# An MLP and adapter layer on eight cores: 38 of the 43 gate pairs by Strassen's seven products, with |s| turned pair by pair

### What does this kernel compute?

```python
xn = _layernorm(x, axis=-1)                       # x: 2 x 4096 x 4096
x = x + _L0_attn_ref(xn, w_gate, w_up, w_down) + _L0_ffn_ref(xn, ...)

def _L0_attn_ref(x, w_gate, w_up, w_down):        # I = 11008, H = 4096
    s = silu(einsum('bsh,ih->bsi', x, w_gate))
    _, idx = top_k(-abs(s), int(0.5 * I))         # the smaller half of |s| of a token
    s = s with those entries set to 0
    s = s * einsum('bsh,ih->bsi', x, w_up)
    return einsum('bsi,hi->bsh', s, w_down)

def _L0_ffn_ref(x, W_base, b_base, W_gate, W_thr, b_thr, A_w, B_w):   # E = 8, R = 16
    base = einsum('bsd,od->bso', x, W_base) + b_base
    gate = softmax(xf @ W_gate.T); thr = sigmoid(xf @ W_thr + b_thr) * 0.125
    w = relu(gate - thr), normalized over the experts
    h = einsum('nd,erd->ner', xf, A_w)
    return base + einsum('ner,ne,eor->no', h, w, B_w) * 2
```

### What was edited?

Only the i-tiles of five pairs (FT) are now computed in the plain way; the other 38 pairs become groups of kind "g" ahead of the base product in the loop of seven products. For each such pair VectorE makes the weight sums and collects the products in fp32, ScalarE takes silu of the collected blocks into a pair buffer, and `take_pair` takes the maxima, turns the pair and, for every fourth pair, takes |s|. The five plain pairs are read back from DRAM and turned beside these. The head's matmuls stand right behind the first nine plain tiles; the sums of the activations are made during those tiles; the bisecting begins behind the last gate pair. Ten instead of eleven masked pairs go back over DRAM during the up product, so 24 instead of 23 are left for the down stage.

```diff
-EV = ([(q, 0) for q in range(NF)] + [(q, 1) for q in range(NF)]
-      + [(q, h) for q in range(NF, IT) for h in range(2)])
+FT = [0, NP, 1, NP + 1, 2, NP + 2, 3, NP + 3, 4, NP + 4]
+NPL = len(FT) // 2
+
+EV = [(q, 0) for q in range(NF)] + [(q, 1) for q in range(NF)] + [(NF, 0), (NF, 1)]
...
-HE = NEV - 40
-
-
-NGI = 2 * IT
+HE = 2 * NF
+
+
+NGI = 2 * len(FT)
...
-G_U = NQ
-NG = NQ + NP
+G_B = NP - NPL
+G_U = G_B + NQ
+NG = G_U + NP
+
+
+
+TP = []
+for _g in range(G_B):
+    TP.append((_g, _g + NPL, False))
+    if _g % 2 == 1 and _g // 2 < NPL:
+        TP.append((_g, _g // 2, True))
+NTG = (len(TP) + 3) // 4
+TGK = [2 * min(4, NP - 4 * n) for n in range(NTG)]
 
 
 def kind(g):
-    return "b" if g < G_U else "u"
+    return "g" if g < G_B else "b" if g < G_U else "u"
...
 P_OWN = NP - NRES
-NRM = 11
+NRM = 10
...
-for _u in range(P_OWN - 2, NP):
-    JOBS += [("r", _u - P_OWN + 2)] + ([("o", _u)] if _u >= P_OWN else [])
+for _u in range(P_OWN - 1, NP):
+    JOBS += [("r", _u - P_OWN + 1)] + ([("o", _u)] if _u >= P_OWN else [])
...
-CNT_AT = list(range(2, 18)) + list(range(20, 36))
-TH_G = NQ + 31
+CNT_AT = [G_B + i for i in list(range(3, 19)) + list(range(21, 37))]
+TH_G = G_U + 32
...
-    gw_off = ([R0 + 32768 + 4096 * i for i in range(5)]
-              + [16384 * 6 + 4096 * i for i in range(4)]
+    gw_off = ([16384 * 6 + 4096 * i for i in range(4)]
               + [16384 * 5 + 4096 * i for i in range(4)]
+              + [R0 + 32768 + 4096 * i for i in range(5)]
               + [RAW0 + 4096 * i for i in range(3)]
               + [TS0 + 4096 * i for i in range(2)])
     gw = [at(f"gw{i}", o, 2048, F16) for i, o in enumerate(gw_off)]
     assert len(gw) == NFI
...
-    tb = [at("tb0", 16384 * 5, 8192, F16), at("tb1", 16384 * 6, 8192, F16),
-          at("tb2", TS0, 4096, F16), at("tb3", CO0 + 4096, 2048, F16),
-          at("tb4", 0, 3072, F16)]
-    sl = at("sl", 8192, 3 * TOK, F16)
+    tb = [at(f"tb{i}", R0 + 16384 * i, 8192, F16) for i in range(2)]
+    sst = [at(f"sst{i}", R0 + 32768 + 4096 * i, 2048, F16) for i in range(2)]
+    sl = at("sl", R0 + 40960, 2048, F16)
...
-    hdw = at("hdw", 16384 * 2, KT * 137, F16)
-    h32 = at("h32", 16384 * 3, TOK, F32)
-    h16 = at("h16", 16384 * 3 + 4096, TOK, F16)
+    hdw = at("hdw", 0, KT * 137, F16)
+    h32 = at("h32", R0 + 40960, TOK, F32)
+    h16 = at("h16", R0 + 45056, TOK, F16)
...
+            for e, (ft, h) in enumerate(EV):
+                p, r = FT[ft] % NP, FT[ft] // NP
                 c = r * TOK + h * 512
                 i = e % NSTG
                 sync.wait_ge(aEV, e + 1)
                 sync.dma_start(out=s_h[p, :, c:c + 512], in_=ss[i][:, :]).then_inc(dSS[i], 16)
...
-                while nt < len(TURNS) and turn_at(nt) <= e:
+            nt = 0
+            for g in range(G_B):
+                while 4 * (nt + 1) <= len(TP) and TP[4 * nt + 3][0] < g:
                     store_turn(nt)
                     nt += 1
-            assert nt == len(TURNS)
+                sync.wait_ge(aSI, 4 * (g + 1))
+                sync.dma_start(out=s_h[g + NPL, :, :], in_=sst[g % 2][:, :]
+                               ).then_inc(dS2[g % 2], 16)
+                if g % 2 == 1 and g // 2 < NPL:
+                    if g == 1:
+                        for j in range(NSTG):
+                            sync.wait_ge(dSS[j], 16 * n_stg(NEV, j))
+                        sync.wait_ge(vHT, 1)
+                    else:
+                        sync.wait_ge(vSL, g // 2)
+                    sync.dma_start(out=sl[:, :], in_=s_h[g // 2, :, :]).then_inc(dSL, 16)
+            while nt < NTG:
+                store_turn(nt)
+                nt += 1
...
-            for i in range(NSTG):
-                sync.wait_ge(dSS[i], 16 * n_stg(NEV, i))
-            for b in range(5):
-                sync.wait_ge(dTS[b], 64 * len([t for t in TURNS if t[0] == b]))
-            sync.wait_ge(pHD, NM)
-            sync.wait_ge(pG, NEV)
+            for i in range(2):
+                sync.wait_ge(dS2[i], 16 * (G_B // 2))
+                sync.wait_ge(dTS[i], 64 * len(range(i, NTG, 2)))
             sync.wait_ge(pMT, 1)
-            sync.wait_ge(vX6, 1)
             for p in range(2):
                 ld_sel(selA, TA[0], p).then_inc(dSLA[p], 16)
-                sync.wait_ge(pCH, 3 + 2 * p)
+                sync.wait_ge(pCH, 4 * G_B + 5 + 2 * p)
             for p in range(2):
                 ld_sel(selD, TD[0], p).then_inc(dSLD, 16)
-                sync.wait_ge(pCH, 7)
+                sync.wait_ge(pCH, 4 * G_B + 9)
...
-                if j >= 3:
-                    sync.wait_ge(vPR, JIDX[P_OWN + j - 3] + 1)
                 if j >= 2:
-                    sync.dma_start(out=sb[1][:, :], in_=s_h[P_OWN + j - 2, :, :]
+                    sync.wait_ge(vPR, JIDX[P_OWN + j - 2] + 1)
+                if j >= 1:
+                    sync.dma_start(out=sb[1][:, :], in_=s_h[P_OWN + j - 1, :, :]
                                    ).then_inc(dSB[1], 16)
...
+                if j == NFI - 1:
+                    gpsimd.wait_ge(pTR, 4 * NM)
                     gpsimd.dma_start(out=hdw[:, :], in_=hd_h).then_inc(dHD, 16)
 
             def ld(n):
                 g, k, nk = CHUNKS[n]
-                if n >= NRAWS:
+                if n < NRAWS:
+                    gpsimd.wait_ge(pGW, 14 if n == 0 else 16)
+                else:
...
-            gpsimd.wait_ge(pG, 2 * NF)
-            gpsimd.wait_ge(vHT, 1)
             for g in range(NG):
                 for n in range(CHUNK0[g], CHUNK0[g + 1]):
...
-                        if n == 0 and p == 6:
-                            tensor.wait_ge(vX6, 1)
+                        if n == 0 and p == 1:
+                            tensor.wait_ge(vX1, 1)
                         if k0 == 0:
                             if q < 8:
-                                tensor.wait_ge(aEV, NEV - 8 + 1 + [
-                                    ev_bank(e) for e in range(NEV - 8, NEV)].index(q % 8))
-                                if q == 7:
-                                    tensor.wait_ge(vST, 1)
+                                m = (q - HE) % 8
+                                if m < NEV - HE:
+                                    tensor.wait_ge(aEV, HE + m + 1)
+                                else:
+                                    tensor.wait_ge(aHD, 2 * (m + 1))
                             else:
                                 tensor.wait_ge(vEV, q - 8 + 1)
+                            if q == 7 * G_B + 7:
+                                tensor.wait_ge(vST, 1)
...
+                    if n == 4 * G_B + 2:
 
                         tensor.wait_ge(vMX, 1)
-                        tensor.wait_ge(aEV, NEV - 8 + 1 + [
-                            ev_bank(e) for e in range(NEV - 8, NEV)].index(7))
-                        view = ps[7].bitcast(F16)
+                        tensor.wait_ge(vEV, 7 * G_B)
+                        view = ps[(7 * G_B + 7) % 8].bitcast(F16)
                         for m in range(NM):
                             ins = tensor.transpose(view[:, m * 128:(m + 1) * 128],
                                                    rmx[:, m * 128:(m + 1) * 128], eye[:, :])
...
+            gate(HE)
+            gate(HE + 1)
             scalar.preload_act_table(AT.Exp)
             scalar.wait_ge(vGS, 1)
             scalar.activation(out=e8[:, :], in_=gs[:, :], func=AT.Exp).then_inc(aEX, 1)
             scalar.activation(out=th8[:, :], in_=g9[:, 8::9], func=AT.Tanh,
                               bias=bthh[:, :], scale=0.5).then_inc(aEX, 1)
             silu_set()
-            for e in range(HE + 8, NEV):
-                gate(e)
+            for g in range(G_B):
+                if g == 0:
+                    scalar.wait_ge(vHT, 1)
+                elif g >= 2:
+                    scalar.wait_ge(vST2, g - 1)
+                    scalar.wait_ge(dS2[g % 2], 16 * (g // 2))
+                for i, (r, c) in enumerate(((0, 1), (1, 0), (0, 0), (1, 1))):
+                    scalar.wait_ge(vCO, 4 * g + i + 1)
+                    scalar.activation(
+                        out=sst[g % 2][:, r * TOK + c * 512:r * TOK + (c + 1) * 512],
+                        in_=cof[r][:, c * 512:(c + 1) * 512], func=AT.Silu).then_inc(aSI, 1)
...
             def take(e):
 
-                it, h = EV[e]
-                i = e % NSTG
+                h = EV[e][1]
                 vector.wait_ge(aEV, e + 1)
                 m = rmx[:, h * 512:(h + 1) * 512]
-                di(vector.tensor_tensor(out=m, in0=m, in1=ss[i][:, :], op=OP.max))
-                for b, i0, k in GROUPS:
-                    if i0 <= it < i0 + k:
-                        n = TIDX[i0]
-                        if it == i0 and h == 0 and TPREV[n] is not None:
-                            vector.wait_ge(dTS[b], 64 * TUSE[TPREV[n]])
-                        di(turned(b, i0, k, it, h, ss[i][:, :]))
+                di(vector.tensor_tensor(out=m, in0=m, in1=ss[e % NSTG][:, :], op=OP.max))
```

(179 more changed lines are left out.)

24 lines of the change are left out of this document (2 added, 22 removed).

### Where does the old version spend its time?

One profiled execution on the slowest core, in us unless ns is written; L12 is line 12 of the kernel. 1 busy time (PEld: TensorE's weight loads), 2 busy tenths in 40 slices (PEclk: granted clock), 3 DMA queues, 4 the chain that ended last, 5 costly groups with the idle time before them and its releaser, 6 DMA issues.

```text
span 3964.5 us, 47956 instructions; the slowest of 8 cores (3950.7 to 3964.5 us)
## 1 busy us (share of the span) xinstructions
PE 3876.7 (98%) x18328; PEld 1773.9 (45%) x18328; DVE 1609.7 (41%) x2428; ACT 1170.9 (30%) x812; POOL 371.8 (9%) x694
## 2 busy tenths in 40 slices
PE   5999999999999999999999999999899999999999
PEld 3444444445444444444444444444344444444444
DVE  5111221111332788868888555787720000000000
ACT  3100000000100889998999891000000000000000
POOL 1000000000000111111111111000000000000000
PEclk9999999999999999999999999999999999999999
DMA  9466676665466877776566666878985665565664
GB/s 230 87 114 127 126 130 115 117 118 114 86 116 122 171 141 143 156 142 132 109 135 110 132 111 121 178 172 189 271 206 109 126 123 109 123 126 107 126 124 85
DMA packets 214818, 533.33 MB, mean 135 GB/s; under 512 B 43200, under 2 KB 100032, under 8 KB 211392
## 3 DMA queue, kind: packets, MB, share of 16 engines
q0 software_dynamic: 99360, 357.72, 52.5%
q1 hardware_dynamic: 115232, 172.54, 13.5%
HBM read 734.23 MB, written 102.24 MB: 211 GB/s over the span
## 4 chain that ended last, share of the span: by engine, by line
PE 90%; DVE 5%; DMA 4%; issue 1%; DVEq 0%; ACT 0%; SPq 0%; ACTq 0%; POOLq 0%
PE q L637 90%; DMA xb<-x 2%; DMA ph<-u_scr 1%; DMA raw<-wuF 1%; DVE tmp L1209 1%; DVE tmp L1214 1%; DVE ph L1216 1%; DVE lns L928 0%; DVE junkD L1157 0%; DVE tmp L1206 0%; DVE tsm L1077 0%; DVE tsm L1075 0%; DVE xn L948 0%; DVE uo L1113 0%; DVE tsm L1073 0%
## 5 line engine op out<-in xcount | busy, mean ns | idle before, releaser
L637 PE MATMUL q<-ph,raw 128*128 128x512 f16 x5504 | 1195.9, 380 | 22.6 <-DVE ph L1216 21.2
L637 PE MATMUL q<-xv,tsm 128*128 128x512 f16 x4720 | 1066.8, 379 | 1.6 <-DVE s L1127 1.0
L889 ACT ACTIVATE junkA<-selA,mid 128x5504 int8<-128x5504 f16 x192 | 937.4, 4882 | 87.3 <-DMA selA<-a_scr 70.1
L637 PEld LDWEIGHTS q<-ph,raw 128*128 128x128 f16 x5504 | 539.4, 98 | 679.0 <-issue 35.7
L637 PEld LDWEIGHTS q<-xv,tsm 128*128 128x128 f16 x4720 | 461.7, 98 | 560.7 <-issue 6.3
L637 PE MATMUL q<-xv,gw 128*128 128x512 f16 (+2 forms) x2800 | 612.2, 376 | 7.1 <-ACT b L817 7.1
L637 PE MATMUL q<-b,gw 128*128 128x512 f16 (+2 forms) x2800 | 610.1, 375 | 0.0
L637 PE MATMUL q<-xv,raw 128*128 128x512 f16 x1888 | 447.6, 380 | 12.1 <-DVEq L1080 11.4
L972 DVE TENSOR_TENSOR rmx<-rmx,ss 128x512 f16<-128x512 f16 x172 | 73.2, 425 | 914.4 <-ACT ss L828 913.6
L637 PEld LDWEIGHTS q<-xv,gw 128*128 128x128 f16 x2800 | 272.6, 98 | 329.1 <-issue 8.1
L1335 DVE TENSOR_TENSOR zb<-q,zb 128x512 f32<-128x512 f32 x64 | 41.3, 687 | 927.9 <-PE q L637 927.2
(11 more groups left out here) (99 smaller groups left out, 1207.6 us busy)
## 6 DMA issues: line engine op xcount, KB each, us to landing
gw<-wgF POOLq DMA_DIRECT2D x172, 512.0 KB, 9.4
raw<-wuF POOLq DMA_DIRECT2D x172, 512.0 KB, 6.7
raw<-wdF POOLq DMA_DIRECT2D x112, 448.0 KB, 5.0
raw<-wbF POOLq DMA_DIRECT2D x64, 512.0 KB, 6.9
raw<-wdF POOLq DMA_DIRECT2D x56, 480.0 KB, 4.9
s_scr<-ss SPq DMA_DIRECT2D x172, 128.0 KB, 3.5
u_scr<-uo POOLq DMA_DIRECT2D x34, 512.0 KB, 7.8
selA<-a_scr SPq DMA_DIRECT2D x12, 1376.0 KB, 11.5
```

What stands on the lines that cost most here:

```text
L637: ins = tensor.matmul(out, lhsT, rhs, start=start, stop=stop)
L889: ins = scalar.activation(out=junkA[:, :], in_=selA[:, p * HALF:(p + 1) * HALF], func=AT.Sign, bias=mid[:, t:t + 1], scale=-1.0, accum_out ...
```

### How long did it take before?

| | before |
|---|---|
| median of 3 runs | 3967.08 us |
| lowest, highest | 3964.47, 4246.31 us |
| profiled execution, its time | 3966.01 us |
| profiled execution, span of the slowest core | 3964.5 us |
| PE busy | 3876.7 us (98%), 18,328 instructions |
| DVE busy | 1609.7 us (41%) |
| ACT busy | 1170.9 us (30%) |
| mean granted TensorE clock | 0.995 to 0.996 on all cores |

### What did the forecast say?

The prediction took TensorE to bound the kernel in the gate. From 3967 us it took 131 for fewer matmuls and added 5 for VectorE's load and 4 for the down product: 3845 us, range 3828 to 3885.

### Did it help?

Run time went down by 2.7%.

The changed kernel takes 3862.59 us (median of 4 runs, 3856.87 to 4074.31), the kernel before 3967.27 us (median of 4 too); the ratio is 0.9734, with a 95% interval of 0.9709 to 0.9758. That is 105 us less. One of the four executions had four cores at a mean clock of 0.93 (4074.31 us); the other three took 3856.87, 3857.74 and 3867.44 us, so that by their median the gain is 109 us. By single cores it is a little larger: over the cores whose mean granted clock was at least 0.993, the median span is 3843.7 us against 3957.7 us.

A forecast was written before the change was run, and what follows sets the result against it.

The forecast's parts named there:

- 608 matmuls fewer: In the 38 gate pairs, 112 matmuls instead of 128 each; at 0.2155 us a matmul, 131 us less on TensorE's path.
- VectorE's load in the pairs: In the gate pairs, some 18 us of added VectorE work per 24.1 us pair, up to 23; 5 us lost over 38 pairs.
- the moved start should cost about what it cost before: At the moved start of the seven products: one wait of 4.7 us, as before, so nothing added to the sum.
- The term for the down product: In the down product, whose first pass already waits 21.2 us for masks: one more mask left to it adds 4 us.
- The strongest way to the other side: In every gate pair, serial work holds TensorE about 3 us, giving back 115 us and ending at 3960 us; no separate chance.

### Why the prediction held, and which of its terms were off

**The main cause: 608 matmuls fewer, on the engine that bounds the stage.** A gate pair takes 112 matmuls instead of 128, and the trace shows exactly 608 instructions fewer and 126.7 us less busy time of TensorE. With one product of each of the 38 pairs made twice, so that the pair has 128 matmuls again and all the rest of the new scheme stays, 123.3 us came back on the median core and the kernel stood 9.3 us above the one before. (The median core is the median span of the cores whose mean granted clock was at least 0.993.) The forecast put 131 us on this term (608 x 0.2155 us), and 114.0 of them arrive on the median core (3957.7 to 3843.7 us), 105 by the median times of the slowest core.

**VectorE's load in the pairs costs almost nothing, as forecast.** The forecast gave 18 us of its work in an ordinary pair of 24.1 us, up to 23 in the busiest, and 5 us of loss. Its busy share is about 70% from 600 us on, with TensorE busy 100.00 of 100 us and 465 matmuls, as in the up product before. When the load that brings a plain pair back from DRAM was issued one pair earlier, the busiest pairs lost 1.4 us in all. The pairs from 500 us on lost 1.35 us on the mean of the eight cores. The turn of 1,024 columns takes 1.22 us, not 1.4.

**The step that failed: "the moved start should cost about what it cost before", one wait of 4.7 us.** This term was mis-sized: the sum had nothing for it, and the seams, where the plain tiles give way to the pairs of seven products and where the base product begins, cost some 13 us more of waiting than before. Three parts of it were seen:

- The head's work on VectorE now lies right ahead of weight sums that TensorE needs. Before, it lay among plain tiles, where TensorE did not wait for it. All eight cores wait 6.3 to 6.4 us near 241 us. With the sixteen small turns of the head put into later pairs, the wait was 0 on all cores and the median core 6.6 us faster.
- The load that brings a plain pair back from DRAM was issued four gate tiles of 512 columns ahead in the old kernel; now it is issued in the same pair, in one case behind 2.5 MB of stores. VectorE stood up to 12.23 us for it, and TensorE waited 2.2 to 12.2 us between 246 and 500 us (mean of the cores 6.8), most on the core that ended last. Issued one pair earlier, the waits were 1.4 us on every core at full clock; the median core was 3.5 us faster, which by itself is within the scatter of the cores. These waits fall in the pairs for which the forecast had its 5 us, but it gave them for VectorE's work and had no term for this load.
- The base product, whose start was the one wait of 4.7 us on every core before, still has waits at its start, 2.1 to 8.5 us (mean 4.9), beside the new ones.

By waits, mean of the eight cores: 6.35 at the head, 6.8 for the loads and 4.9 at the base product, less the 4.7 of before, are 13.4 us. All waits of TensorE together grew by 16.2 us on that mean, where the forecast had 9 in its sum. On the slowest core 108.3 of the 131 us arrived (3964.5 to 3856.2 us of span): its idle time grew by 18.4 us, and its busy time fell by 4.3 us less than the count. The clock accounts for the latter as far as it can be worked out: behind a long wait TensorE ran at a granted clock of 0.50 for some 5 us and lost about 2.4 us. This core had three such waits (6.35, 10.6 and 7.4 us) where the old start had one, an estimate of 4.8 us. Of the 17.6 us between the 3845 us forecast and the 3862.6 measured, 4.9 lie between that median and the 3857.74 us of the profiled execution; the waits and the clock account for the rest.

With the small turns of the head put off and the load issued one pair earlier, both in one kernel, the median core took 3832.0 us, 125.7 us under the kernel before; that is the 131 us of the count but for 5.3 us. Since the time is that of the slowest core, a wait whose length differs by core (2.2 to 12.2 us) can cost more than its mean.

**The term for the down product was too large.** The forecast added 4 us for one more mask left to that stage. The waits for masks and for the loads of that stage were 21.5 us on the mean of the cores before and 22.1 us after: 0.6 us more. This error of 3.4 us hides part of the one above, so the forecast came as near as it did partly by luck.

**The strongest way to the other side did not come.** It was that the serial work inside a pair would hold TensorE 3 us in every pair and give back 115 us. From 600 to 900 us TensorE waited for nothing in any of a dozen pairs on the slowest core.

What stays open: the waits where the base product begins (7.4 us in one of them on the slowest core, VectorE there standing 16.8 us for a weight load). The DMA engines were full at that time (share 1.00 from 1210 to 1224 us), and the loads of |s| for the bisecting were issued at 1196.66 and 1211.51 us, but no run took these waits apart. Nor was the changed kernel run on the same chip as its mended form; the 11.7 us between them rest on cores at full clock and on the waits at the seam, 14.5 us from 200 to 1150 us on the mean of the cores in the changed kernel and 3.1 us in the mended one.

### What carries over to other kernels?

When a stage is bound by TensorE, a scheme with fewer products is worth its count of matmuls times their measured spacing, as long as the added work of the other engines fits into a pair's time (here VectorE was about 70% busy, and the few pairs with 23 of 24.1 us of its work cost 1.4 us in all). Look for the loss not in the steady pairs but at the seam: list what an engine in program order must finish before the first work that the bounding engine needs (here a 20 us head with a round trip to ScalarE), and what a load that was once prefetched now stands behind. Both are mended by moving work, not by cutting it.

### What did the runs show of the hardware?

- A wait of 6.35 us of TensorE and one of 10.6 us are each followed by some 5 us at granted clock 0.50 (its 1.2 GHz level), so each cost about 2.4 us more than its length. A wait of 4.73 us in the kernel before was followed by the same slow start, eight matmuls in 3.57 us instead of 1.89:

```profile
1278.28 3.57 PE L637 MATMUL q<-xv,raw 128*128 128x512 f16 x8 [4.73 <-DVEq L1080]
```

- SyncE's issue of one 512 KB store took 0.32 us at 307.67 us and 4.42 us at 331.84 us, right behind four stores of 512 KB, which took 11.51 us together from the first issue to the end of the last. So issuing itself slows down behind many queued bytes; what holds it was not tested.
- On the chip of the experiments, cores at a granted clock of 0.81 were seen with TensorE 100% busy. Core 6 of the kernel with the head's turns put off and the load issued earlier, at 150 to 200 us and at 300 to 350 us, with the matmul spacing at about 0.26 us in the first (192 in 50 us) and 0.216 in the second (twenty in 4.32 us):

```profile
150.00:200.00 50.00, 50.00 (x192) 20.71 (x191) 14.35 (x16) 3.58 (x6) 1.58 (x3) 0.81 0.24 45
...
300.00:350.00 50.00, 50.00 (x234) 22.62 (x233) 38.90 (x59) 4.91 (x8) 4.22 (x8) 1.00 0.71 137
```

The Trainium skill, "TensorE: Matmul & The Clock Gate", section "Seeing it yourself", tells of a limit at 13/16 of the clock for dense matmuls on three or more cores of a die, held while the load lasts. The level agrees with the 0.81 here; that it lasts does not, since the load was as dense at 1.00 by 300 us. Nor did the whole die share it: cores 4 and 5 of the same die were at 1.00 from 150 to 200 us.
